# Attention over 128 graphs: value rows behind queries and keys in a step, and banks swapped

## The edit

In the steps with whole-quad units alone (13 and later), TensorE issues the query and key units first and the values behind them; the output rows stay last. The query unit goes to bank_b and the key unit to bank_a, the other way round than before, in steps 11 and 12 too, and the waits follow the banks. ScalarE's three copies of a step are put in the same new order: query unit, key unit, values. In the first steps, up to 12, values stay where they were.

```diff
@@ -345,7 +345,7 @@
 
             if t.number is None or 11 <= t.number < LATE - 5:
                 b = t + 5
-                return [(b.of_quad, b.slot, i, (bank_a, bank_b)[i], t.count(2, i - 21)) for i in range(2)]
+                return [(b.of_quad, b.slot, i, (bank_b, bank_a)[i], t.count(2, i - 21)) for i in range(2)]
             units = {LATE - 5: [(0, 0)], LATE - 4: [(0, 1)], LATE - 3: [(0, 2), (2, 0)], LATE - 2: [(0, 3), (2, 1)],
                      LATE - 1: [(2, 2)], LATE: [(2, 3)]}
             done = sum(len(units[n]) for n in units if n < t.number)
@@ -579,11 +579,12 @@
                 u = t - 2
                 if u.within(B):
                     transposed_output(u)
-                b = t + 2
-                if b.within(B):
-
-                    pe.wait_ge(v_saved, b.count(1))
-                    values(b)
+                v = t + 2
+                v_first = (t + 3).early
+                if v_first:
+
+                    pe.wait_ge(v_saved, v.count(1))
+                    values(v)
                 b = t + 3
                 units = qk_of_step(t)
                 if b.early:
@@ -600,25 +601,29 @@
 
                         pe.wait_ge(pair_saved, b.count(2))
                     if t.number == 12:
-                        pe.wait_ge(qk_saved, 2)
+                        pe.wait_ge(qk_saved, 1)
                     qk_chunk(b, 1, bank_b)
                 for n, (b, c, i, bank, number) in enumerate(units):
                     if n == 0 and i is not None:
                         pe.wait_ge(hT_low, b.count(1, SLOTS))
                     if (t + 3).early:
 
-                        pe.wait_ge(pair_saved, (t + 3).count(2, n + 1))
+                        pe.wait_ge(pair_saved, (t + 3).count(2, 1 if bank is bank_a else 2))
                     elif bank is bank_a:
 
                         pe.wait_ge(y_done, t.count(1, -2))
                     elif i is not None:
 
-                        pe.wait_ge(qk_saved, t.count(2, -22))
+                        pe.wait_ge(qk_saved, t.count(2, -23))
                     else:
 
                         pe.wait_ge(qk_saved, number - len(units))
                     last = qk_quad(b, c, i, bank) if i is not None else qk_pair(b, c, bank)
                     last.then_inc(qk_ready, 1)
+                if not v_first and v.within(B):
+
+                    pe.wait_ge(v_saved, v.count(1))
+                    values(v)
                 u = t - 2
                 if u.within(B):
                     if not (u - 1).within(B):
@@ -627,10 +632,11 @@
 
                     pe.wait_ge(oT_low, u.count(1, 1))
 
-                    if units and units[0][3] is bank_b:
+                    in_a = [unit[-1] for unit in units if unit[3] is bank_a]
+                    if in_a:
+                        pe.wait_ge(qk_saved, in_a[0])
+                    elif units:
                         pe.wait_ge(y_done, t.count(1, -2))
-                    elif units:
-                        pe.wait_ge(qk_saved, units[0][-1])
                     else:
                         pe.wait_ge(pair_saved, (t + 3).count(2, 1))
                     output_rows(u)
@@ -849,21 +855,23 @@
                     high_oT(u)
                 if t.within(B):
                     normalise_last(t)
-                b = t + 2
-                if b.within(B):
-                    save_v(b)
+                units = qk_of_step(t)
+                v = t + 2
+                if (t + 3).early:
+                    save_v(v)
+                elif units:
+                    save_unit(*units[0])
                 b = t + 1
                 if b.within(B):
                     exponentials(b, (0, 1))
-                units = qk_of_step(t)
                 u = t - 2
                 if u.within(B) and not u.late:
                     load_rows(u)
                 b = t + 3
                 if b.early:
                     save_qk(b, 0, bank_a)
-                elif units:
-                    save_unit(*units[0])
+                elif len(units) > 1:
+                    save_unit(*units[1])
                 for b in h_made(t):
                     if b.within(B):
                         high_hT(b)
@@ -875,8 +883,8 @@
                     save_qk(b, 1, bank_b)
                     for unit in units:
                         save_unit(*unit)
-                elif len(units) > 1:
-                    save_unit(*units[1])
+                elif v.within(B):
+                    save_v(v)
                 if moves_shared(t):
                     move_last_blocks(t)
 
```

## The program it belongs to

```python
h = jnp.maximum(_layernorm(x, axis=-1), 0.0)
q, k, v = (split_heads(h @ W.T) for W in (Wq, Wk, Wv))        # 16 heads of 32
a = jnp.einsum('bhnd,bhmd->bhnm', q, k) * scale + (adj + adj)[:, None]
a = jnp.where(jnp.any(a != 0, axis=-1, keepdims=True), a, -jnp.inf)
p = jax.nn.softmax(a, axis=-1)
p = jnp.where(jnp.isnan(p), 0.0, p)
o = jnp.einsum('bhnm,bhmd->bhnd', p, v)
x = x + merge_heads(o) @ Wo.T
```

## Baseline

| | |
|---|---|
| median of 3 runs | 1733.94 us (1733.09 to 1735.51) |
| the profiled execution | 1739.3 us, span 1737.5 us |
| granted TensorE clock, mean | 0.998 |
| TensorE matmuls, busy | 1720.8 us, 99% of the span |
| TensorE weight loads, busy | 1412.6 us, 81% |
| VectorE busy | 1452.4 us, 84% |
| ScalarE busy | 1300.6 us, 75% |
| GpSimd busy | 921.3 us, 53% |
| TensorE's share of the chain that ended last | 95% |

### Its profile

The page is one execution under the profiler, slowest core; times in us unless marked ns, Lnnn a source line. Parts: engine busy times, 40 slices in busy tenths (PEclk is TensorE's granted clock), DMA queues, the critical chain, the costliest instruction groups (busy, mean ns, idle before and its releaser), DMA issues.

```text
span 1737.5 us, 46381 instructions
## 1 busy us (share of the span) xinstructions
PE 1720.8 (99%) x14916; PEld 1412.6 (81%) x14916; DVE 1452.4 (84%) x5774; ACT 1300.6 (75%) x5348; POOL 921.3 (53%) x1028
## 2 busy tenths in 40 slices
PE   9899999999999999999999999999999999999998
PEld 8788888888888888888888888888888888888886
DVE  6899778888888888888888888888888888888877
ACT  5877667777777777777777777777777777777776
POOL 4766545555555555555555555555555555555332
PEclk9999999999999999999999999999999999999999
DMA  7577546566666566566665665666656666656443
GB/s 216 139 188 207 165 138 185 160 177 190 162 177 189 156 184 178 165 181 167 172 190 167 173 188 158 179 177 170 184 161 175 193 165 172 191 149 167 132 137 98
DMA packets 216196, 296.34 MB, mean 171 GB/s; under 512 B 57360, under 2 KB 78096, under 8 KB 215952
## 3 DMA queue, kind: packets, MB, share of 16 engines
q1 hardware_dynamic: 181472, 229.13, 47.2%
q10 hardware_dynamic: 34480, 64.24, 13.2%
HBM read 127.40 MB, written 33.68 MB: 93 GB/s over the span
## 4 chain that ended last, share of the span: by engine, by line
PE 95%; DMA 1%; ACT 1%; SPq 1%; POOL 1%; DVE 0%; issue 0%; ACTq 0%; DVEq 0%; POOLq 0%
PE bank_a L496 13%; PE bank_a L497 13%; PE bank_a L498 13%; PE bank_c L496 8%; PE quad L512 8%; PE bank_o L555 7%; PE bank_c L497 7%; PE bank_b L498 7%; PE bank_b L497 7%; PE bank_b L496 7%; PE bank_c L498 7%; ACT pr L745 1%; DMA spread<-row_stats 1%; DMA xs<-in_x 0%; SPq L424 0%; SPq L419 0%
## 5 line engine op out<-in xcount | busy, mean ns | idle before, releaser
L1205 POOL TENSOR_TENSOR pr<-pr,inv_live 128x512 f32<-128x512 f32 x381 | 452.3, 1201 | 751.7 <-DVE inv_live L1011 751.4
L745 ACT ACTIVATE pr<-a,negmax 128x128 f32<-128x128 f32 x2032 | 789.4, 393 | 2.8 <-DVE negmax L1041 1.6
L1041 DVE CUSTOM_DVE_ANT_0 a<-quad,adj 128x128 f32<-128x128 f32 x2032 | 444.7, 284 | 3.5 <-PE quad L512 3.0
L1024 DVE STREAM_TRANSPOSE blocks<-pr 128x1024 f32<-128x1024 f32 x252 | 313.6, 1244 | 125.2 <-issue 107.9
L745 ACT ACTIVATION_READ_ACCUMULATOR pr<-a,negmax 128x1 f32 x2032 | 388.7, 191 | 0.0
L1050 DVE TENSOR_REDUCE absmax<-a 128x8 f32<-128x1024 f32 x254 | 308.2, 1214 | 0.0
L799 ACT CAST o_hi<-bank_o 128x512 fp32r<-128x512 f32 x126 | 73.8, 586 | 244.1 <-PE bank_o L555 244.1
L496 PE MATMUL bank_c<-w_hi_v,h_hi 128*128 128x512 f32 x512 | 216.9, 424 | 0.1
L497 PE MATMUL bank_c<-w_lo_v,h_hi 128*128 128x512 f32 x512 | 203.9, 398 | 0.0
L498 PE MATMUL bank_c<-w_hi_v,h_lo 128*128 128x512 f32 x512 | 200.3, 391 | 0.0
L496 PE MATMUL bank_a<-w_hi_o,o_hi 128*128 128x512 f32 x500 | 194.9, 390 | 0.4 <-DVE o_lo L987 0.4
(11 more groups left out here) (127 smaller groups left out, 3180.6 us busy)
## 6 DMA issues: line engine op xcount, KB each, us to landing
prT<-blocks SPq DMA_DIRECT2D x2004, 64.0 KB, 2.7
xTs<-in_xT SPq DMA_DIRECT2D x62, 512.0 KB, 4.2
rows<-in_x ACTq DMA_DIRECT2D x124, 256.0 KB, 3.9
out<-rows SPq DMA_DIRECT2D x124, 256.0 KB, 4.7
xs<-in_x ACTq DMA_DIRECT2D x59, 512.0 KB, 4.9
spread<-row_stats SPq DMA_DIRECT2D x62, 256.0 KB, 4.5
adjs<-in_adj SPq DMA_DIRECT2D x64, 128.0 KB, 3.8
xs<-in_x SPq DMA_DIRECT2D x5, 512.0 KB, 7.6
```

Of the source, the lines that this page charges most:

```text
L745: last = nc.scalar.activation(probs_of(b)[:, i, :], scores_of(b)[:, i, :], ACT.Exp, bias=negmax[:, b.parity, i:i + 1], scale=-1.0, accum_o ...
L1024: nc.vector.transpose(blocks[b.parity][:, :, heads, :].rearrange("p j h q -> p h j q"), pr[:, heads, :].rearrange("p h (j m) -> p h j m", ...
L1041: last = nc.vector.tensor_tensor_reduce(out=scores_of(b)[:, i, :], in0=quad[r][:, c, :], in1=adj2[:, b.parity, :], scale=-SCALE, scalar=3. ...
L1205: nc.gpsimd.tensor_tensor(probs_of(b)[:, heads, :], probs_of(b)[:, heads, :], inv_live[:, b.parity, heads].unsqueeze(2).to_broadcast([P, K ...
```

## Forecast, written ahead of the run

TensorE, busy for 99% of the span, was taken to bound the kernel. Two steps losing 2.2 us each add 4.4 us to 1733.9, about 1738 us, 8 times in 10 between 1730 and 1743.

## On the chip

About level: a run takes 0.36% more time than it did.

| | before | after |
|---|---|---|
| median of 7 runs | 1733.94 us (1732.69 to 1735.51) | 1740.92 us (1738.75 to 1741.88) |
| ratio to before, 95% interval | | 1.0036 [1.0027, 1.0046], or 6.2 us (4.7 to 8.0) |
| the profiled execution | 1739.3 us, span 1737.5 us | 1741.63 us, span 1739.8 us |

The change made the kernel slower by 0.36%. The executions compare cleanly when they are cut at the scores of each batch, the narrow matmuls that start a step on TensorE. The times are taken from the timelines of TensorE, the last row up to the end of the span; the last three columns are the kernels of the experiments.

A forecast was written before the change was run, and what follows sets the result against it.

The forecast's parts named there:

- The steady steps give nothing, because the extra 0.17 us of the block behind the narrow matmuls belongs to the place.: Steady steps: queries, now first behind the 32 narrow matmuls, pay the 0.17 us that values paid; step length stays.
- The rival that the surcharge would vanish: Some 116 steps: no surcharge with queries behind narrow matmuls, up to 0.17 us gained each, near 1719 us; any faster result 0.20.
- The new place of ScalarE's copies frees the banks in time.: Steady steps: ScalarE copies one bank per place about as late as before; output rows have their bank free in time.
- The query unit in bank_b waits about 1.3 us for the chunk's copy.: Steps 11 and 12: the query unit needs bank_b, just filled by the chunk ahead; new wait of about 1.3 us.
- The output rows wait about 0.9 us for the key unit's copy.: Steps 11 and 12: output rows need bank_a directly behind the key unit that fills it; wait of about 0.9 us.
- Two steps lose and nothing else does.: Only steps 11 and 12 lose, 2.2 us each, 4.4 us together; nothing later gives them back.

## Looking back

### Why the prediction was right, and which term it missed

The main cause: in steps 11 and 12, where pair chunks and whole-quad units meet, the swapped banks make TensorE refill a bank directly behind the block that filled it, twice in each step, so it waits for ScalarE's copies. The two steps grew from 38.08 to 43.00 us. With the two banks put back there, and all else as changed, they took 38.08 us again and the kernel took 1736.38 us, a ratio of 1.0006 [0.9995, 1.0017] to the kernel before timed beside it; the changed kernel, 1740.92 us, had a ratio of 1.0036 [1.0027, 1.0046] to the kernel before timed beside that. With only those banks swapped in the kernel before, it rose by 5.0 us (ratio 1.0029 [1.0016, 1.0042]).

The forecast was 1738 us, 4.4 us above the kernel before; measured were 6.2 us more. The mechanism was the one forecast; its price was set somewhat low, and one smaller loss was not seen. Step by step:

- *The steady steps give nothing, because the extra 0.17 us of the block behind the narrow matmuls belongs to the place.* Right. Values took 2.89 us there before; queries take 2.90 us there after, and values 2.72 us in their new place. Steps 13 to 118 took 1405.56 us in both kernels. The rival that the surcharge would vanish, and the kernel gain about 20 us, was not met. The Trainium skill, "TensorEngine Tiling (Array Packing)", Key Properties, says that "Changing tiling mode (not just tile) drains the TensorE". The trace agrees as far as it goes: the extra time follows the change from 32-wide to 128-wide matmuls, whichever block comes next; that a drain is what takes the time, no run here shows. Of the 0.17 us, 0.11 us lies between the first and the second matmul; the rest is spread over the other eleven, and no run here shows why.
- *The new place of ScalarE's copies frees the banks in time.* Right in the steady steps: TensorE shows no wait in them.
- *The query unit in bank_b waits about 1.3 us for the chunk's copy.* Right: from the last 12 matmuls of the chunk to the unit it takes 2.72 us from start to start, where it took 1.44 us before, so 1.28 us. The two times that the forecast subtracted, 197.71 and about 196.5, give 1.2 us, so the last tenth of a microsecond was not worked out.
- *The output rows wait about 0.9 us for the key unit's copy.* Right in kind, a little small: the key unit, in bank_a, takes 3.72 us to the next block instead of 2.72, so 1.00 us. The restart behind each wait, which the sum left out, costs 0.07 and 0.09 us more. A step therefore lost 2.45 us where 2.2 us were forecast, and the two of them 4.9 us where 4.4 us were.
- *Two steps lose and nothing else does.* This step failed: the late steps were put at nothing without a look at them. There the first of two pair units still uses bank_a, and with values moved behind them that unit of step 121 stands directly behind the narrow matmuls and waits 1.02 us for VectorE's addition of the residual from that bank. The other five of steps 119 to 124 are 0.06 to 0.07 us shorter each, so the six took 70.76 us with the banks of steps 11 and 12 put back, against 70.08 us before, and 70.08 us again once the old order of the late steps was put back too.

The sum by rows is then 4.9 + 0.7 = 5.6 us, against 6.2 us (4.7 to 8.0) measured. In the profiled executions the finish behind step 124 differs too. There the attention output waits for moved blocks or for VectorE: 0.91 us before, 1.71 us in the changed kernel, 1.26 us with the banks put back, and 1.11 us with the banks and the old late order put back. One execution of each does not show whether the late order adds to this wait. The profiled execution of the changed kernel also lost 1.46 us behind that, while the granted clock was at half in the row for 1730 to 1732 us below. The view is the busy time of each engine in a window; the column behind POOL is the granted clock.

```profile
1725.00:1730.00 5.00, 2.64 (x45) 2.16 (x40) 1.95 (x4) 2.71 (x7) 1.04 (x1) 0.86 0.13 45
1730.00:1732.00 2.00, 2.00 (x19) 1.42 (x12) 0.61 (x1) 0.58 (x1) 0.00 (x0) 0.50 0.00 0
```

The other three variants, which differ from the kernel before in parts of the change only, show 0.99 or 1.00 from 1720 to 1734 us, so this loss of 1.46 us may be that of one execution; whether the timed runs of the changed kernel have it stays open.

### What to carry to other kernels

When a block moves or two buffers change places in a software pipeline, look first at the steps that differ from the steady one: where two phases overlap, and at the end. There a bank can be refilled directly behind the block that filled it, with no other block to hide its copy; here two such steps made up 4.9 of some 6 us, while 106 steady steps did not move. Not every step with such an order waits: of two late steps whose first unit stands in the same place and uses the same bank, one waited 1.02 us and the other not at all, as the engine that frees the bank was earlier there. Cut two executions at the same instruction of each step and compare stretches; that tells in one table where a small difference lies, and which part of it is only the start.

### What was not expected of the hardware

The start varies by as much as the change costs: step 11 began between 179.40 and 181.00 us in four of the profiled executions and at 185.80 us in that of the kernel before. There GpSimd stood idle for 9.60 us until the DMA that loads the broadcast row statistics (spread) had landed (2.31 us in the execution of after), TensorE then idled for 5.00 us ahead of the scores at 51.22 us, and the granted clock was 0.71 from 48 to 52 us and 0.50, the 1.2 GHz level, from 52 to 56 us; the execution of after shows 1.00 in both. In this execution an idle stretch near the start was thus followed by some time at half clock: its scores at 51.22 us were 4.23 us behind those of after (46.99 us), and the next ones 6.66 us behind. These are the two windows of before, in the same view as above:

```profile
48.00:52.00 4.00, 0.78 (x12) 0.78 (x16) 3.90 (x15) 3.65 (x15) 3.48 (x4) 0.71 0.44 86
52.00:56.00 4.00, 4.00 (x35) 3.20 (x28) 2.83 (x11) 2.68 (x14) 3.72 (x3) 0.50 0.62 185
```
